# Two scans with the last layers beside them: where TensorE's products of the last layers stand in a slot

## The chip, the cores and the metric

The kernel runs as one program on the 8 cores of one Trainium2 chip. Each core works on 2 of the 16 batches, without exchange between cores. The metric is the device time of the slowest core in microseconds. Before the change it was 699.63 us as the median of three runs (699.06 to 700.69).

## The reference

Input x is (16, 128, 256): 16 batches, 128 time steps, 256 features. The reference goes through two layers:

- x = x + attention(attention(x)): two attention blocks over the 128 time steps.
- x = x + FFN(oscillator(x)): a coupled oscillator is stepped through time with RK4. Each of the 128 steps has four sub-steps, and each sub-step needs `tanh(q) @ coupling.T` with a 256 x 256 matrix. Its 128 states q go through a gated FFN (256 to 768 to 256).
- x = x + attention(GRU(x)): a GRU cell runs through the 128 steps, `r = sigmoid(i_r + h_r)`, `z = sigmoid(i_z + h_z)`, `n = tanh(i_n + r * h_n)`, `h = (1 - z) * n + z * h`, where h_r, h_z, h_n are three products of h with 256 x 256 matrices. Behind it stands linear attention in two chunks of 64 steps, with 16 heads and decay.
- x = x + FFN(conv(x)): a causal convolution over 16 taps and a quantised gated FFN (256 to 704 to 256).

Both scans are sequential: the oscillator's 512 sub-steps one after the other, the cell's 128 steps one after the other. The cell's input of a step needs the gated FFN's output of that step, and the linear attention's first half needs the cell's first 64 steps only.

## The kernel before, in words

`attention_stage` computes the first line. `scan_stage` computes everything else, in *slots*. A slot is one RK4 sub-step of the oscillator; the function `timeline` goes through `now` from 0 to S + LAG = 135 and through i = 0, 1, 2, 3, and the slot is 4 * now + i. Every engine has its own queue, written out in the order of this loop, and meets the others by semaphores only. In slot 4 * now + i stand:

- *osc*: the oscillator's sub-step. ScalarE takes the tanh of the state (L1399). VectorE takes the rest that bf16 loses of it (`tanh_rest`, L1700). TensorE forms the coupling product as 12 small matrix products of 128 x 128 with two columns (L1501), the last four of which wait for the rest. VectorE evaluates the polynomial part by a scan instruction (`polynomials`, L1712), then adds the coupling (`state`, L1725, or L1722 in the last sub-step). Every four steps, TensorE adds the drive into the same bank ahead (`fill`, L1491, three products).
- *cell*: the GRU cell's step, LAG = 7 steps behind. TensorE forms the r products in i = 0, the n products in i = 1, the z products in i = 2 (L1520, 12 each), nothing in i = 3. ScalarE takes the tanh of r in i = 1 (L1460), of n in i = 2 (L1464), of z in i = 3 (L1467). VectorE does the reset (L1763) in i = 2 at once behind `tanh_rest` and ahead of the oscillator's scan; it waits for the n products of the slot before. Behind the scan come the oscillator's third value (L1745), the candidate (L1769), and the state. In i = 3 come the difference (L1774) and behind the state the update (L1779), in the next i = 0 the new hidden state (L1751) and its bf16 rest (L1757).
- *gated*: the FFN of the first layers for four time steps at a time, spread over 12 slots behind them; TensorE's share is a fixed count of products per slot (`TILE_SLOTS`: 12, 12, 12, 12, 0, 0, 12, 12, 0, 6, 12, 24), the lines L1590, L1606, L1619, L1629.
- *beside*: the last layers of the first 64 steps (`last_layers`, half 0). Each engine's part of it is a generator that yields the slot of its next instruction, and a table `slots` says which that is. `beside(slot)` issues all that is planned for the slot. The stretch is slots 288 to 522. Beyond slot 539 (`END`), the second 64 steps follow at once.

In slots from 512 on there is no osc any more: the cell has its last steps alone.

The table is made by `slots_beside`, a planner that follows chains of dependent steps. A step is put `gaps.get((before, engine), 1)` slots behind the one before it, by the pair of engines, and then moved on to the next slot that isn't `taken`. For TensorE a slot is taken where the gated FFN has products (the slots 0, 1, 2, 6, 9, 10, 11 of each 16 are taken, where slots 3 and 7 with 12 products are not). So TensorE's products of the last layers stand in slots 3, 4, 5, 7, 8, 12, 13, 14, 15 of 16. Such a group is, for example, four products for queries and keys (L2122), one of 256 columns for the values' projection (L2134), four small ones for scores (L2148 and L2149), six small ones for scores times values (L2169), two transposes of x3 (L2213) or a pair with 352 columns for gate and up (L2236), pairs with 256 for down (L2264).

`timeline(osc, cell, gated, early, late)` calls `early` behind osc and ahead of cell, and `late` at the slot's end. ScalarE's queue has the last layers as `early`, GpSimd's has them as `late`, VectorE has a loop of its own, with the last layers' step first in the slot. TensorE's had them as `late`:

```
            beside = both_halves(layers["tensor"], pe)
            timeline(osc, cell, gated, nothing, beside)
            beside(END)
```

Of the kernel before, what the change touches and what calls it, by code (L numbers as in the profile page):

```python
# [1027 lines left out]
def slots_beside(first):  # L1028

    slots = {}

    gaps = {("pe", "dve"): 2, ("pool", "dve"): 2, ("dve", "pe"): 0, ("act", "pe"): 0}

    busy = {at for at, matmuls in TILE_SLOTS.items() if matmuls > (12 if at % 4 == 3 else 0)}


    tight = {at for at in range(4 * TILE) if at % 4 == 0}  # L1040
    tight_for_wide = tight | {3, 6, 10}
    wide = ("gate_up_scaled", "gate_by_up", "h_steps", "decayed")

    def taken(engine, name, slot):
        if engine == "pe":
            return slot % 4 < 2 if slot >= 4 * S else slot % (4 * TILE) in busy
        return engine == "dve" and slot % (4 * TILE) in (tight_for_wide if name[0] in wide else tight)

    def place(engine, names, slot, before):
        for name in names:  # L1050
            if before:
                slot += gaps.get((before, engine), 1)
            while taken(engine, name, slot):
                slot += 1
            for one in name if isinstance(name, list) else [name]:
                slots[one] = slot
            before = engine
        return slot, before

    def chain(start, *links):  # L1060
        at = start
        for engine, *names in links:
            at = place(engine, names, *at)
        return at

    at = chain((first, None), ("pool", "constants"), ("act", ("squares", 0, 0), ("squares", 0, 1)),
               ("dve", ("hn", 0, 0), ("hn", 0, 1), ("hn_mid", 0, 0), ("hn_mid", 0, 1)))
    split_at, pe_at = chain(at, ("dve", ("squares_mid", 0, 0), ("squares_mid", 0, 1))), at
    for n in range(8):
        if n >= 1 and slots["qk_split", n - 1] > pe_at[0]:  # L1070
            pe_at = (slots["qk_split", n - 1], "dve")
        pe_at = chain(pe_at, ("pe", ("qk", n)))
        act_at = chain(pe_at, ("act", ("qk_hi", n)))
        split_at = chain(max(act_at, split_at), ("dve", ("qk_split", n)))
    for n in range(2):
        pe_at = chain(max((slots["qk_split", 7], "dve"), pe_at), ("pe", ("sizes", 2 * n)))
        slots["sizes", 2 * n + 1] = slots["sizes", 2 * n]
    at = chain(max(pe_at, split_at), ("dve", ["size_q", "size_k"]))
    pe_at, at = at, chain(at, ("dve", ["inverse", "value_scale"]))
    for b in range(B):  # L1080
        pe_at = chain(pe_at, ("pe", *(("v", b, c, n) for c in range(2) for n in range(2))))
        at = pe_at = chain(max(at, pe_at), ("act", ("v_hi", b)), ("dve", ("v_split", b)))
    for u in range(4 * B):
        at = chain(at, ("pe", ("scores", u, 0), ("scores", u, 1)), ("dve", ("decayed", u), ("pr_mid", u)),
                   ("pe", ("values", u, 0), ("values", u, 1)))
    at = chain(at, ("dve", "on"), ("act", ("ss", 1), ("ss", 0)), ("dve", [("var", 0), ("var", 1)]), ("pool", "factor"),
               ("dve", "y"), ("pe", "y_turned"), ("act", "y_hi"), ("dve", "y_mid"), ("pe", ("proj", 0), ("proj", 1)),
               ("dve", ("x3", 0), ("x3", 1)))
    chain(at, ("act", "x_half"), ("pe", "x3_turned"), ("act", "x_t"))
    at = chain(at, ("dve", *(("conv", tap, c) for tap in range(TAPS) for c in range(2))), ("pe", "conv_turned"),  # L1090
               ("dve", ("x_steps", 0), [("x_steps", 1), ("x_steps", 2)], ("x_steps", 3), "xq"), ("pe", "xq_turned"), ("act", "xqt"))
    for n in range(GATE_PARTS):
        at = chain(at, ("pe", ("gate_up", n)), ("dve", ("gate_up_scaled", n)))
        if n < 2:
            chain(at, ("act", ("th", n)))
    at = chain(at, ("dve", ("gate_by_up", 0), ("gate_by_up", 1), *(("h_steps", n) for n in range(4)),
                           [("h_steps", n) for n in range(4, 6)], ("h_steps", 6), ("h_rounded", 0),
                           ("h_rounded", 1)), ("act", "hq"), ("dve", "second_hq"),
               ("pe", *(("hq_turned", n) for n in range(3))), ("act", ("hqt", 0), ("hqt", 2)), ("dve", ("hqt", 1)),
               ("pe", *(("down", n) for n in range(IC // 2))), ("dve", "scaled", "o"))  # L1100
    assert at[0] < 4 * (S + LAG)
    return slots
# [24 lines left out]
def scan_stage(nc, x1, hidden, tiles, ready, last, layers):  # L1127
# [25 lines left out]
    with ExitStack() as ctx:  # L1153
# [139 lines left out]
        def timeline(osc, cell, gated, early, late):  # L1293

            for now in range(S + LAG):
                for i in range(4):
                    if now < S:
                        osc(now, i)  # L1300
                    early(4 * now + i)
                    if now >= LAG:
                        cell(now - LAG, i)
                    for tile in range(TILES):
                        since = now - (tile + 1) * TILE
                        if 0 <= since < TILE_LAG:
                            gated(tile, 4 * since + i)
                    late(4 * now + i)

        def nothing(slot):  # L1310
            pass

        slots = slots_beside(4 * (HALF_STEPS + LAG + 1))

        END = 4 * (S + LAG)
        slots_after = defaultdict(lambda: END, slots_before_end(END))

        def both_halves(layer, *args):

            return in_slots(itertools.chain(layer(*args, 0, ps, slots), layer(*args, 1, ps, slots_after)))  # L1320
# [161 lines left out]
        def _(pe):  # L1482
# [165 lines left out]

            pe.wait_ge(prep, PREP)
            beside = both_halves(layers["tensor"], pe)  # L1650
            timeline(osc, cell, gated, nothing, beside)
            beside(END)

        @block.vector
# [1002 lines left out]
```

## Time and profile before

| | |
|---|---|
| median of 3 runs | 699.63 us |
| the profiled execution | 699.27 us |
| its span, slowest core | 697.2 us (other cores from 694.0) |
| TensorE busy | 599.6 us, 86% |
| VectorE busy | 515.9 us, 74% |
| ScalarE busy | 232.6 us, 33% |
| GpSimd busy | 347.8 us, 50% |
| chain that ended last | TensorE 60%, VectorE 11%, ScalarE 7% |

Busy time of TensorE is counted from a product's start to its modelled end, and a product of two columns lasts 0.17 us by it, though the next one starts 0.03 us later. So a share of busy time says little of how full the engine is; the starts in the timeline do. Times in the views are microseconds from the start of the span. A row of the timeline has the start, the length, engine, line and operation, and in brackets the idle time ahead and what ended it. Rows with x2 and more are merged.

### The profile page before, as it was taken

How to read it: one execution, taken by the hardware profiler on the slowest of the kernel's cores; microseconds unless marked ns; L12 is line 12 of the kernel's file. 1: busy time of each engine (PE TensorE's matmuls, PEld its weight loads, DVE VectorE, ACT ScalarE, POOL GpSimd, SP SyncE). 2: the span in 40 equal slices, each digit the busy share in tenths (PEclk: the TensorE clock that was granted, in tenths of full speed). 3: DMA queues.
4: the chain of work that ended last, by engine and by line, in shares of the span. 5: the costliest groups of instructions: out<-in, count | busy, mean ns of one | idle time of the engine just before them, and what ended most of it. 6: DMA issues, size and time to landing. Idle time of an engine off the chain costs nothing.

```text
span 697.2 us, 40786 instructions; the slowest of 8 cores (694.0 to 697.2 us)
## 1 busy us (share of the span) xinstructions
PE 599.6 (86%) x16006; PEld 521.3 (75%) x16006; DVE 515.9 (74%) x3352; ACT 232.6 (33%) x1122; POOL 347.8 (50%) x1372
## 2 busy tenths in 40 slices
PE   7899764688989889988888899999999988988773
PEld 3346543588888888888888889899999888888661
DVE  4564757878888877887777787777777899886745
ACT  2455242223535234423222334332233323332211
POOL 4579794544545444554444454445445455452310
PEclk9999855555555555555555555555555555555557
DMA  6940000000000000000000000000000000000000
GB/s 160 303 145 3 0 2 2 2 5 5 5 5 3 5 5 5 5 4 5 4 4 5 5 5 5 4 5 5 5 5 5 5 5 4 5 5 12 1 1 8
DMA packets 4724, 13.40 MB, mean 19 GB/s; under 512 B 946, under 2 KB 2290, under 8 KB 4404
## 3 DMA queue, kind: packets, MB, share of 16 engines
q1 hardware_dynamic: 4384, 10.60, 5.2%
q8 instruction: 126, 2.06, 1.2%
q14 instruction: 66, 0.54, 0.3%
q10 hardware_dynamic: 148, 0.20, 0.1%
HBM read 10.54 MB, written 0.26 MB: 15 GB/s over the span
## 4 chain that ended last, share of the span: by engine, by line
PE 60%; DVE 11%; ACT 7%; issue 5%; POOL 0%; DVEq 0%; POOLq 0%; ACTq 0%
PE s_ps L1501 28%; PE s_ps L1520 11%; ACT r_th L1399 6%; PE s_ps L1590 5%; PE s_ps L1629 4%; DVE r_later L1725 4%; PE s_ps L1606 2%; PE s_ps L2169 2%; DVE r_last_q L1722 2%; PE s_ps L1491 1%; PE s_ps L2122 1%; PE s_ps L2207 1%; ACT c_n L1464 1%; PE s_ps L1619 1%; PE s_ps L2148 1%
## 5 line engine op out<-in xcount | busy, mean ns | idle before, releaser
L1501 PE MATMUL s_ps<-r_th,w_c_mid 128*128 128x2 bf16 x2048 | 176.9, 170 | 45.5 <-ACT r_th L1399 45.0
L1501 PEld LDWEIGHTS s_ps<-r_th,w_c_mid 128*128 128x128 bf16 x2048 | 135.9, 104 | 72.5 <-ACT r_th L1399 65.7
L1501 PE MATMUL s_ps<-r_th,w_c_hi 128*128 128x2 bf16 x2048 | 166.7, 165 | 0.0
L1520 PE MATMUL s_ps<-hidden,w_hh_hi 128*128 128x2 bf16 x1536 | 145.5, 165 | 3.3 <-DVE hidden L1751 3.3
L1520 PE MATMUL s_ps<-hidden,w_hh_mid 128*128 128x2 bf16 x1536 | 145.3, 165 | 0.0
L1399 ACT ACTIVATE r_th<-r_later 128x4 f32<-128x4 f32 x384 | 79.9, 208 | 192.9 <-DVE r_later L1725 190.9
L1501 PEld LDWEIGHTS s_ps<-r_th,w_c_hi 128*128 128x128 bf16 x2048 | 141.4, 107 | 0.6
L1520 PE MATMUL s_ps<-c_h_mid,w_hh_hi 128*128 128x2 bf16 x1536 | 134.6, 165 | 0.0
L1342 POOL TENSOR_TENSOR r_scaled<-r_coef,r_later 128x8 f32<-128x8 f32 x384 | 78.7, 205 | 110.3 <-DVE r_later L1712 109.9
L1501 PE MATMUL s_ps<-r_th_mid,w_c_hi 128*128 128x2 bf16 x2048 | 126.5, 166 | 0.8 <-DVE r_th_mid L1700 0.3
L1520 PEld LDWEIGHTS s_ps<-hidden,w_hh_hi 128*128 128x128 bf16 x1536 | 122.0, 104 | 3.9 <-DVE hidden L1751 3.6
L1520 PEld LDWEIGHTS s_ps<-hidden,w_hh_mid 128*128 128x128 bf16 x1536 | 122.0, 104 | 0.1
L1700 DVE TENSOR_TENSOR r_th_mid<-r_th 128x4 bf16<-128x4 f32 x512 | 84.5, 165 | 49.4 <-ACT r_th L1399 44.0
L1520 PEld LDWEIGHTS s_ps<-c_h_mid,w_hh_hi 128*128 128x128 bf16 x1536 | 111.5, 104 | 0.1
L1725 DVE SCALAR_TENSOR_TENSOR r_later<-s_ps,r_later 128x16 f32<-128x16 f32 x384 | 67.1, 175 | 46.0 <-PE s_ps L1501 36.0
L1501 PEld LDWEIGHTS s_ps<-r_th_mid,w_c_hi 128*128 128x128 bf16 x2048 | 94.3, 104 | 2.2 <-DVE r_th_mid L1700 0.9
L1348 POOL TENSOR_TENSOR r_terms<-r_scaled,r_first 128x8 f32<-128x8 f32 x256 | 60.3, 236 | 37.2 <-POOL r_scaled L1342 0.4
L1338 POOL TENSOR_TENSOR r_terms<-r_coef,r_first 128x8 f32<-128x8 f32 x128 | 27.3, 213 | 78.1 <-DVE r_first L1738 78.0
L1712 DVE TENSOR_TENSOR_SCAN r_later<-r_later,r_terms 128x32 f32<-128x32 f32 x256 | 57.3, 224 | 3.4 <-POOL r_terms L1348 1.1
L1590 PE MATMUL s_ps<-r_first,w_w 128*128 128x8 bf16 x768 | 57.0, 176 | 0.0
L1590 PE MATMUL s_ps<-g_a_mid,w_w 128*128 128x8 bf16 x768 | 55.5, 167 | 0.0
L1399 ACT ACTIVATE r_th<-r_last_q 128x4 f32<-128x4 f32 x127 | 26.1, 205 | 85.2 <-DVE r_last_q L1722 85.1
(355 smaller groups left out, 1661.2 us busy)
## 6 DMA issues: line engine op xcount, KB each, us to landing
l_w<-in_w_gate_up SPq DMA_DIRECT2D x1, 1408.0 KB, 19.0
g_w_f<-in_gate_w SPq DMA_DIRECT2D x1, 768.0 KB, 7.3
g_w_f<-in_up_w SPq DMA_DIRECT2D x1, 768.0 KB, 9.3
g_w_f<-in_down_w SPq DMA_DIRECT2D x1, 768.0 KB, 10.9
g_ih<-in_w_ih SPq DMA_DIRECT2D x1, 768.0 KB, 12.9
c_w<-in_w_hh SPq DMA_DIRECT2D x1, 768.0 KB, 14.3
l_qkv<-in_w_qkv SPq DMA_DIRECT2D x1, 768.0 KB, 21.2
l_w<-in_w_down SPq DMA_DIRECT2D x1, 704.0 KB, 20.4
```

Source lines behind the costliest of these rows:

```text
L1338: TT(out, coef[:, i], h_i, ALU.mult).then_inc(terms_ready, 1)
L1342: TT(scaled[:], coef[:, i], h_i, ALU.mult).then_inc(scaled_ready, 1)
L1348: TT(out, scaled[:], third_pair[:] if i == 3 else pair(t, 0), ALU.add).then_inc(terms_ready, 1)
L1399: nc.scalar.activation(th[:], q, ACT.Tanh).then_inc(tanh_ready, 1)
L1501: return nc.tensor.matmul(out[:, n * B:(n + 1) * B], w[:, m, n * P:(n + 1) * P], x[:, m], start=False, stop=True, skip_group_check=True)
L1520: mm = nc.tensor.matmul(out, w[:, k, c * P:(c + 1) * P], x, start=False, stop=True, skip_group_check=True)
L1590: mm = nc.tensor.matmul(out[:, c].rearrange("p (s b) -> p s b", b=B), w[:, k, c * P:(c + 1) * P], x, start=c + k + n == 0, stop=True, skip ...
L1606: mm = nc.tensor.matmul(down_ps[:, n], down_w[:, c, n * P:(n + 1) * P], x[:, c, :], start=n == 0 and c == 0 and x is f_hi, stop=True, skip ...
L1629: nc.tensor.matmul(out.rearrange("p s b -> p (s b)"), w[:, k, c * P:(c + 1) * P], x, start=False, stop=True, skip_group_check=True)
L1700: TT(th_mid[:].rearrange("p (c b) -> p c b", c=2), th[:].rearrange("p (c b) -> p c b", c=2), th_hi, ALU.subtract).then_inc(mid_ready, 1)
L1712: nc.vector.tensor_tensor_scan(h_record(t, i + 1).rearrange("p w s -> p (w s)"), q_record(t, i).rearrange("p w s -> p (w s)"), terms_of(t, ...
L1725: STT(out=q_record(t, i + 1)[:, :, 1:STEPS:2], in0=field(t, i).unsqueeze(2).broadcast_to(spread), scalar=A[i], in1=total.unsqueeze(2).broa ...
```

## The change

Two edits. In the planner's table of gaps the entry for "a TensorE step behind a ScalarE step" (0 slots) goes, so that the default of 1 slot holds for it. In TensorE's queue the last layers' products change from the end of the slot to right behind the coupling products, in front of the cell's and the gated FFN's.

```diff
-    gaps = {("pe", "dve"): 2, ("pool", "dve"): 2, ("dve", "pe"): 0, ("act", "pe"): 0}
+    gaps = {("pe", "dve"): 2, ("pool", "dve"): 2, ("dve", "pe"): 0}
...
             beside = both_halves(layers["tensor"], pe)
-            timeline(osc, cell, gated, nothing, beside)
+            timeline(osc, cell, gated, beside, nothing)
             beside(END)
```

## Rows read from the trace of the kernel before

**Rows 1.** The head of the page.

```profile
span 697.2 us, 40786 instructions; the slowest of 8 cores (694.0 to 697.2 us)
```

**Rows 2.** Waits, 403 to 634 us: us in total, times, longest.

```profile
ACT r_th L1399 <- DVE r_later L1725: 83.0, 109, 1.1
```

**Rows 3.** Windows: us, then busy us of each engine, clock, DMA.

```profile
core 4: us, PE busy (x) PEld busy (x) DVE busy (x) ACT busy (x) POOL busy (x), PEclk, DMA share, GB/s
403.40:633.30 229.90, 216.85 (x6575) 202.85 (x6575) 184.72 (x1365) 73.79 (x427) 114.84 (x535) 0.50 0.02 5
```

**Rows 4.** Timeline, slot 418, ScalarE and VectorE.

```profile
538.02 0.21 ACT L1399 ACTIVATE r_th<-r_later 128x4 f32<-128x4 f32 x1 [0.35 <-DVE r_later L1725]
538.35 0.16 DVE L1763 SCALAR_TENSOR_TENSOR c_rn<-c_t_r,s_ps 128x4 f32<-128x4 f32 x1
...
538.80 0.17 DVE L1725 SCALAR_TENSOR_TENSOR r_later<-s_ps,r_later 128x16 f32<-128x16 f32 x1
539.01 0.21 ACT L1399 ACTIVATE r_th<-r_later 128x4 f32<-128x4 f32 x1
```

**Rows 5.** Timeline, slots 333 and 334, TensorE and VectorE.

```profile
450.15 0.17 PE L1520 MATMUL s_ps<-c_h_mid,w_hh_hi 128*128 128x2 bf16 x1
450.25 0.42 PE L2134 MATMUL s_ps<-l_block,t_hn_mid 128*64 128x256 bf16 x1
450.56 0.16 DVE L1763 SCALAR_TENSOR_TENSOR c_rn<-c_t_r,s_ps 128x4 f32<-128x4 f32 x1
450.60 0.18 PE L1501 MATMUL s_ps<-r_th,w_c_mid 128*128 128x2 bf16 x1
...
451.12 0.17 DVE L1725 SCALAR_TENSOR_TENSOR r_later<-s_ps,r_later 128x16 f32<-128x16 f32 x1
```

**Rows 6.** Timeline, TensorE, around two score groups.

```profile
460.36 0.46 PE L1606 MATMUL s_ps<-g_f_mid,w_w 128*128 128x8 bf16 x12
...
460.93 0.24 PE L2149 MATMUL s_ps<-t_q_both,t_k_mid 16*64 16x64 bf16 x1
461.10 0.18 PE L1501 MATMUL s_ps<-r_th,w_c_mid 128*128 128x2 bf16 x1
...
469.03 0.24 PE L2149 MATMUL s_ps<-t_q_both,t_k_mid 16*64 16x64 bf16 x1
469.20 0.23 PE L1491 MATMUL s_ps<-r_drive,l_ident 128*128 128x64 bf16 x1
```

**Rows 7.** Timeline, from the last coupling products to the state.

```profile
481.98 0.24 PE L1501 MATMUL s_ps<-r_th_mid,w_c_hi 128*128 128x2 bf16 x4
...
482.26 0.17 DVE L1725 SCALAR_TENSOR_TENSOR r_later<-s_ps,r_later 128x16 f32<-128x16 f32 x1 [0.18 <-PE s_ps L1501]
```

**Rows 8.** Timeline, slot 358, ScalarE and VectorE.

```profile
475.18 0.21 ACT L1399 ACTIVATE r_th<-r_later 128x4 f32<-128x4 f32 x1 [0.70 <-DVE r_later L1725]
475.60 0.14 DVE L1763 SCALAR_TENSOR_TENSOR c_rn<-c_t_r,s_ps 128x4 f32<-128x4 f32 x1
...
476.03 0.17 DVE L1725 SCALAR_TENSOR_TENSOR r_later<-s_ps,r_later 128x16 f32<-128x16 f32 x1
476.24 0.21 ACT L1399 ACTIVATE r_th<-r_later 128x4 f32<-128x4 f32 x1
```

**Rows 9.** Timeline: TensorE behind slot 428, ScalarE behind slot 478.

```profile
549.14 0.67 PE L2213 MATMUL s_ps<-l_ident_f,f_x_half 128*128 128x128 f32 x2
549.60 0.21 PE L1501 MATMUL s_ps<-r_th,w_c_mid 128*128 128x2 bf16 x1
...
599.41 0.21 ACT L1399 ACTIVATE r_th<-r_later 128x4 f32<-128x4 f32 x1
...
600.62 0.20 ACT L1399 ACTIVATE r_th<-r_last_q 128x4 f32<-128x4 f32 x1 [0.93 <-DVE r_last_q L1722]
```

**Rows 10.** Timeline, slots 514 to 516, VectorE and TensorE.

```profile
636.86 0.17 DVE L1751 SCALAR_TENSOR_TENSOR hidden<-c_e,c_n 128x4 f32<-128x4 f32 x1
...
637.30 0.59 PE L2264 MATMUL s_ps<-l_block,f_hqt 128*128 128x256 bf16 x2
637.68 0.21 PE L1520 MATMUL s_ps<-hidden,w_hh_hi 128*128 128x2 bf16 x1
```

## The prediction

> **What bounds the kernel.** First the page's head: the profiled execution took 699.27 us, 697.2 of them span [rows 1], so 2.1 lie around it. Then the waits of 403 to 634 us: the longest is ScalarE's tanh waiting for VectorE's state, 83.0 us in three of four slots [rows 2]. So the loop coupling products, state, tanh, coupling products sets the pace. Then the windows of the stretch in which the change acts, slots 288 to 511: 224 slots in 229.9 us, 1.026 each, with TensorE busy for 216.85 of them, so it is close behind, and its granted clock at 0.50 of full speed, the 1.2 GHz level [rows 3]. All times below are at that clock.
>
> A slot with nothing extra is read from the timeline: tanh to tanh 538.02 to 539.01, 0.99 us. In it the cell's reset starts at 538.35, the state at 538.80, the next tanh at 539.01 [rows 4]. A slot with last-layer products: the cell's last product starts at 450.15, the last layers' one at 450.25, the next coupling product at 450.60 [rows 5]. TensorE came late here: that slot is 1.08 long by its cell, 0.09 over the undisturbed 0.99. I counted 63 slots of the 224 with last-layer products by the planner's rules; in about 50 TensorE overruns by 0.05 to 0.3 us.
>
> **The change part by part.** Nothing is added and nothing removed: same products, same waits, same DMAs; queues of ScalarE, VectorE, GpSimd and SP keep their order, except for the planner's gap.
>
> *Edit 2, the order in TensorE's queue.* A slot was coupling, cell, gated FFN, last layers. It becomes coupling, last layers, cell, gated FFN. The sum of a slot stays (twelve products take 0.32, the row with x12 less the overlap of its last one, wherever they stand), unless a change of product shape costs more in the new place. Such a change does cost something: behind a 16-row score product the next full product starts 0.17 later (460.93 to 461.10), against 0.05 between score products. But behind the same product it is 0.17 as well when the drive products follow rather than the coupling (469.03 to 469.20) [rows 6]. So the price hangs on the shape left, not on who follows; I take 0 for it, and keep the other end as a rival.
>
> Do the moved products wait? Their inputs from VectorE in the same slot stand in VectorE's queue ahead of the tanh rest, for which the last four coupling products wait anyway. Those from ScalarE are the second edit. So no wait in front of the cell: 0.
>
> What becomes late is the cell's signal. Three cases by the slot's place i in its step:
> - i = 0 (18 slots) and i = 2 (7 slots): the r and z products feed ScalarE's cell tanhs, which are needed a slot later (r) or at the end of the next slot (z). By the working of the next case they would start 0.18 after the coupling's first product and end at 0.35, while the next step tanh comes at 0.73 (451.12 + 0.21 - 450.60) [rows 5]. Hidden: 0, with a gain nowhere; the other end is rival 1.
> - i = 3 (23 slots): there is no cell; the gated FFN's part is late by the moved group, and VectorE reads it only just ahead of the next slot's state, 0.5 in. 0.
> - i = 1 (15 slots): the n products are what VectorE's reset waits for in the next slot, and the reset stands in VectorE's queue right behind the tanh rest and *in front of* the scan, the third value, the candidate and the state. This is on the path.
>
> Price of the last case. Where TensorE is full up to the next coupling product, the cell now ends in front of it: in the example the last n product would start 0.03 ahead of 450.60, at 450.57. A signal from TensorE reaches VectorE 0.04 after a product's end (481.98 + 0.24, then 482.26) [rows 7], and a cell product lasts 0.17 [rows 5]: reset at 450.57 + 0.17 + 0.04 = 450.78, where it was at 450.56. From the reset to the state the queue is dense: 538.35 to 538.80 is 0.45, and where the reset was late of itself, 475.60 to 476.03 is 0.43 [rows 4, 8]. State at 450.78 + 0.44 = 451.22 instead of 451.12 [rows 5]: 0.10 later, and the tanh follows the state by 0.21 whatever happens (476.03 to 476.24) [rows 8]. So a slot of 0.99 becomes 1.09. Below: the queue could make up a little, as in [rows 8], where a reset 0.09 late (0.42 behind the tanh's start, 0.33 in [rows 4]) moved the state by 0.07 (0.85, 0.78); if the signal comes earlier than I think the price is 0.04. Above: 0.14, if the reset starts 0.04 later still.
>
> How many pay. Of the 15 slots with i = 1 that hold last-layer products:
> - in nine (333, 341, 365, 373, 389, 405, 413, 421, 485 by the planner's numbering) TensorE overruns and the next slot holds none: 8 x 0.10 + 0.06 for the ninth, whose next slot is already 1.02, = 0.86;
> - in four (309, 349, 381, 397) the next slot is long already, by its own last-layer products (three) or wide VectorE work (309): 0.04 together;
> - 477 holds two short transposes, and the cell still ends in time: 0; 509 holds three, 0.08 us shy of the full delay: 0.08.
> Sum 0.98. Ends by 0.04 and 0.14 a slot: 0.4 and 1.4.
>
> *Edit 1, the gap.* Without the entry a product that follows a ScalarE copy is planned a slot after it, not in the same slot. Going through the planner's chain only two products move, since elsewhere such a product's slot was taken, or a VectorE step stands between: the turning of x3 from 428 to 429 (its copy from 429 to 430), and the first gate and up product from 478 to 479. Nothing else of the chain moves, for the next step was held up by a taken slot anyway.
> - x3: the pair of transposes takes 0.46, with 0.34 for the coupling and 0.32 for the cell 1.12, 0.13 over the undisturbed 0.99 [rows 9]. Slot 428 loses that: -0.13. Slot 429 is at 1.02 now by other work, so it gains 0.10, and since it has i = 1 slot 430 pays its 0.10: together +0.07.
> - gate and up: the slot with the first pair is 1.21 long, tanh 599.41 to 600.62 [rows 9]. It falls to 0.99: -0.22. The pair itself is 1.21 - 0.34 - 0.32 = 0.55. Slot 479 has no cell (i = 3), but three drive products for the next four steps follow there, an estimate of 0.16 to 0.24 (3 x 64 columns at 1.2 GHz, and a change of shape): 0.34 + 0.55 + 0.20 = 1.09 against 0.99: +0.10. Together -0.12.
>
> *The tail, slots 512 to 539.* There is no coupling, the cell's own chain is the path, and three pairs of down products stand in its way, two of them (514, 518) in front of z. At 514 z's tanh comes 0.38 later (one pair, 637.30 to 637.68), so does the new hidden state: 636.86 becomes about 637.24, and its end 637.41. But the next cell's first product starts only at 637.68, as TensorE is full until then [rows 10]: 0. At 518 the pair is longer and TensorE less full; I estimate +0.1 from the same rows, with ends -0.1 and +0.4 (the whole pair on the path).
>
> *Half 1 of the last layers* stands behind slot 539 in both: 0.
>
> Sum: 0.98 + 0.07 - 0.12 + 0.10 = +1.03 us. The profiled execution's 699.27 would be 700.3. It lies 0.36 below the median of the three runs shown, 699.63, so I add to the median: **700.7 us**, +0.15%. The case's own range, by the ends: 0.4 + 0 - 0.2 - 0.1 = +0.1 to 1.4 + 0.1 + 0 + 0.4 = +1.9, so 699.7 to 701.5.
>
> **The rivals.**
> 1. *Slower: the r and z signals count too.* ScalarE is a queue like VectorE: a cell tanh that waits for late r or z products holds what stands behind it. It decides if the delay reaches past the next step's tanh or the hidden update. Price 0.10 for the 25 slots with i = 0 or 2, 2.5 us on top of 1.03: 703.2. For it: these signals come later by as much as the n signal. Against: the 0.38 us of room worked out above.
> 2. *Faster: the change of shape gets cheaper in front of the cell.* The coupling products' weight loads carry the wait for the tanh; the loads of the cell's n products carry none, so they could be under way during a score or value product. Products on part of the array stand in 40 slots by the planner: 8 of V, 16 of scores, 16 of values. Saved at most 0.12 each (0.17 less 0.05) [rows 6], 4.4 with some slots not overrunning that far: 699.63 + 1.03 - 4.4 = 696.3. Against: [rows 6], twice 0.17, although the wait was long met. The Trainium skill (TensorE: Matmul & The Clock Gate, Part 2) says that TensorE's queue pulls a weight load ahead of running products where the row groups don't conflict or a background buffer is the target, and by that rule 696.3 would come out; the rows of before don't show it for a product behind a smaller one.
> 3. *Nothing:* the reset's delay hides, since the state waits for the coupling products' own end and the signal may come earlier than the modelled ends say: +0.1, 699.7. For it: in [rows 4] the state was limited by the coupling's signal as well as by the queue, to about 0.02, so a small error in the signal's time decides much of the price.
> 4. *The edit doesn't do what it says*, as the gap moves only two products: that is in the sum.
>
> **How the numbers follow.** About 0.2% (1.4 us: 698.2 and 701.0) can be told from no change. Forecast 0.62, of which 0.47 lies below 701.0 and 0.15 above. Rival 1 0.10, rival 2 0.12, rival 3 0.14, something else 0.02, shared. Faster 0.13, the same 0.61, slower 0.26. The range leaves out rival 2 and half of rival 1, near 2 in 10: 698.4 to 702.4.
>
> **What would show it.** In VectorE's reset rows of slots behind the i = 1 slots: a wait for TensorE's cell products (none is listed before), the state 0.61 after the first coupling product instead of 0.51, the slot 1.09. Plain slots stay 0.99, the slots with last-layer products keep their length to 0.01. Slots 478 and 479 swap lengths. Wrong would be: slots with score or value products shorter by 0.1 (rival 2), ScalarE's step tanh queued behind a cell tanh (rival 1), or a wait of TensorE in front of the moved products.

## The result, and the profile after

The changed kernel takes 701.0 us as the median of 20 runs (699.12 to 701.88), the kernel before, run beside it, 699.51 (698.52 to 700.81). The ratio is 1.0016 with a 95% interval of 1.001 to 1.0023: slower by about 0.16%.

The head of the changed kernel's page:

```profile
span 699.4 us, 40785 instructions; the slowest of 8 cores (693.5 to 699.4 us)
```

The spans of single cores differ by 3.2 us before [rows 1] and 5.9 after, so 1 us can't be read from them. It can be read from a stretch in which all cores do the same. Measured on each core from the first coupling product of slot 288 to that of slot 511, and averaged over the 8 cores, it is 229.88 us before and 230.93 after: +1.05. The tail, from there to the last hidden state, is 17.37 and 17.30: -0.07. Together +0.98. Below, "the stretch" is always this one, and the length of a slot is the distance between the first coupling products of two slots, as the median of the 8 cores. From the first product of slot 288 to that of 511 are 223 slots, not the 224 that the prediction divides by, so a slot took 1.031 us on average before, not 1.026; no term of its sum uses that.

The windows of after, the answer to [rows 3], over the same slots (columns as there; on the slowest core alone the stretch is 229.93 before and 231.22 after):

```profile
403.30:634.50 231.20, 217.60 (x6568) 204.15 (x6569) 186.76 (x1365) 74.89 (x427) 115.27 (x535) 0.50 0.02 5
```

The same work at the same clock; only the time is longer. Where VectorE waits says why. The waits of 403 to 636 us after (columns as in [rows 2]):

```profile
ACT r_th L1399 <- DVE r_later L1725: 78.9, 112, 1.1
...
DVE r_later L1725 <- PE s_ps L1501: 13.9, 64, 0.4
DVE c_rn L1763 <- PE s_ps L1520: 1.3, 6, 0.2
```

and of 403 to 634 before:

```profile
DVE r_later L1725 <- PE s_ps L1501: 18.8, 86, 0.5
```

The state waits less often for the coupling products (64 times, not 86), and the reset (`c_rn`) has a row that didn't exist before: six waits for the cell's products (L1520). The view lists waits of more than 0.15 us only; in the timeline the reset starts 0.17 to 0.18 behind the first coupling product in 15 of the 16 slots that follow a slot with i = 1 and last-layer products. The sixteenth is 478: slot 477 holds two short transposes only, as the prediction says. VectorE is late by itself now, so its wait for the coupling is shorter. The example of [rows 5], slots 333 and 334, in the timeline after:

```profile
449.85 0.42 PE L2134 MATMUL s_ps<-l_block,t_hn_mid 128*64 128x256 bf16 x1
...
450.20 0.18 PE L1520 MATMUL s_ps<-hidden,w_hh_hi 128*128 128x2 bf16 x1
...
450.52 0.17 PE L1520 MATMUL s_ps<-c_h_mid,w_hh_hi 128*128 128x2 bf16 x1
...
450.54 0.17 PE L1501 MATMUL s_ps<-r_th,w_c_mid 128*128 128x2 bf16 x1
...
450.72 0.16 DVE L1763 SCALAR_TENSOR_TENSOR c_rn<-c_t_r,s_ps 128x4 f32<-128x4 f32 x1
450.80 0.23 DVE L1712 TENSOR_TENSOR_SCAN r_later<-r_later,r_terms 128x32 f32<-128x32 f32 x1
...
451.13 0.17 DVE L1725 SCALAR_TENSOR_TENSOR r_later<-s_ps,r_later 128x16 f32<-128x16 f32 x1
451.34 0.21 ACT L1399 ACTIVATE r_th<-r_later 128x4 f32<-128x4 f32 x1
```

The last layers' product stands in front of the cell's now, and the last n product starts 0.02 ahead of the coupling's first one. From that first coupling product on, the reset starts 0.18 later (450.72 - 450.54; before it started 0.04 ahead), the state 0.59 later (before 0.52), and the slot has become 1.056 long instead of 0.988.

By groups of slots, the stretch divides so (after minus before):

| | slots | us |
|---|---|---|
| slots behind an i = 1 slot with last-layer products, 382 and 430 among them | 15 | +0.97 |
| x3's turning, 428 and 429 | 2 | +0.02 |
| gate and up, 478 and 479 | 2 | -0.16 |
| all other slots with last-layer products | 57 | +0.74 |
| slots right behind those | 24 | -0.67 |
| the rest, 368 among it | 123 | +0.13 |

The fourth and fifth rows belong together: the order moves length over the border of two slots. The table says where time went, and not which edit took it there. That is read from experiments 2 to 4.

### The profile page after: what moved, and what is told of

Read it like the earlier page. It is cut to its first block, busy times and chain, and to the rows that moved or that the text cites. A ratio compares the mean times of both kernels' runs of the same rounds, so it can differ in the third digit from the quotient of the medians.

```text
span 699.4 us, 40785 instructions; the slowest of 8 cores (693.5 to 699.4 us)
## 1 busy us (share of the span) xinstructions
PE 602.6 (86%) x16006; PEld 524.4 (75%) x16006; DVE 517.8 (74%) x3352; ACT 233.9 (33%) x1122; POOL 348.6 (50%) x1372
## 4 chain that ended last, share of the span: by engine, by line
PE 60%; DVE 11%; ACT 8%; issue 5%; POOL 0%; DVEq 0%; POOLq 0%
PE s_ps L1501 28%; PE s_ps L1520 11%; ACT r_th L1399 6%; PE s_ps L1590 5%; PE s_ps L1629 4%; DVE r_later L1725 4%; PE s_ps L1606 2%; PE s_ps L2169 2%; DVE r_last_q L1722 2%; PE s_ps L1491 1%; PE s_ps L2207 1%; PE s_ps L2122 1%; ACT c_n L1464 1%; PE s_ps L1619 1%; PE s_ps L2148 1%
## 5 line engine op out<-in xcount | busy, mean ns | idle before, releaser
L1520 PE MATMUL s_ps<-hidden,w_hh_hi 128*128 128x2 bf16 x1536 | 146.7, 166 | 3.3 <-DVE hidden L1751 3.3
L1520 PE MATMUL s_ps<-hidden,w_hh_mid 128*128 128x2 bf16 x1536 | 145.3, 165 | 0.0
L1520 PE MATMUL s_ps<-c_h_mid,w_hh_hi 128*128 128x2 bf16 x1536 | 134.6, 165 | 0.0
L1520 PEld LDWEIGHTS s_ps<-hidden,w_hh_hi 128*128 128x128 bf16 x1536 | 122.9, 104 | 6.4 <-DVE hidden L1751 3.6
L1520 PEld LDWEIGHTS s_ps<-hidden,w_hh_mid 128*128 128x128 bf16 x1536 | 123.0, 105 | 0.3
L1520 PEld LDWEIGHTS s_ps<-c_h_mid,w_hh_hi 128*128 128x128 bf16 x1536 | 111.5, 104 | 0.0
```

The lines of the kernel that those rows point to most:

```text
L1520: mm = nc.tensor.matmul(out, w[:, k, c * P:(c + 1) * P], x, start=False, stop=True, skip_group_check=True)
```

## The experiments

Where an experiment has a single run, its time decides nothing; what it shows is read from the stretch and its slots. Before stood at 700.3 (first four experiments), 699.85 (next three) and 700.39 (last two).

**1. The order alone.** The changed kernel with the planner's old gap:

```diff
-    gaps = {("pe", "dve"): 2, ("pool", "dve"): 2, ("dve", "pe"): 0}
+    gaps = {("pe", "dve"): 2, ("pool", "dve"): 2, ("dve", "pe"): 0, ("act", "pe"): 0}
```

> Edit 2 alone: the last layers' products right behind the coupling products, the planner's gap as before. Slots 288 to 511 took 229.88 us before and 230.93 after (first coupling product to first coupling product, mean of the 8 cores). Theory A (VectorE's reset, which waits for the n products, carries the loss): all of the loss is in this edit. The 14 slots behind an i = 1 slot with last-layer products show the reset 0.18 after the first coupling product and are 0.07 longer where nothing else limits them. Slot 428's transposes find their copy ready (it ended 0.24 after the coupling's first product), the first gate and up product in slot 478 doesn't (0.5 after): TensorE idles 0.15 in front of the z products there and slot 478 rises from 1.20 to about 1.37. Stretch 231.1 to 231.3. Rival B (the loss comes with the two products that the gap moves): stretch back at 229.9 to 230.0.

One run: 701.56. The stretch is 231.09, +1.21 over before. The slots behind i = 1 have the lengths of the changed kernel (334, 342, 366: 1.056 to 1.057; 382: 1.354), so the order makes them. What missed is slot 478, expected at 1.37 for a wait in front of the cell. It is 1.246, against 1.203 before. The timeline of slots 477 and 478:

```profile
599.31 0.37 PE L2227 MATMUL s_ps<-l_ident,f_xq 128*128 128x128 bf16 x2
...
599.69 0.21 ACT L1399 ACTIVATE r_th<-r_later 128x4 f32<-128x4 f32 x1 [0.71 <-DVE r_later L1725]
...
599.81 0.36 ACT L2309 ACTIVATE f_xqt<-s_ps 128x256 bf16<-128x256 bf16 x1
...
599.96 0.19 PE L1501 MATMUL s_ps<-r_th,w_c_mid 128*128 128x2 bf16 x1
```

The products that ScalarE's copy (L2309) reads moved up in slot 477 with all the others. So the copy starts 0.15 ahead of slot 478's coupling products and is done before they are through. So the order brings no wait ahead of the cell; the other edit only moves work out of slots 428 and 478.

**2. The gap alone.** The kernel before with the new gap (the same line, the other way round). Its order in TensorE's queue is that of before.

> Edit 1 alone: the planner's gap of 1 slot, the last layers' products at the end of the slot as before. Theory A: no reset waits for TensorE, slots 428 and 429 exchange lengths (-0.13 and about +0.10 to +0.15), 430 stays 0.99, 478 and 479 together -0.15. Stretch 229.6 to 229.8 against 229.88 before, time 0.1 to 0.3 us under before, too little to tell by time. Rival B: stretch 230.9, like after.

699.18 against 700.3, ratio 0.9989 (0.998 to 0.9999). The stretch is 229.70, -0.18. Slots 428 and 429: -0.13 and +0.11; 478 and 479: -0.21 and +0.06. A neighbour, 431, lost 0.16 (more on it in experiment 3). The smaller edit is a gain.

**3. Late where it costs.** The changed kernel, with the last layers' products at the end of the slot where i = 1:

```diff
-            timeline(osc, cell, gated, beside, nothing)
+            timeline(osc, cell, gated, lambda s: s % 4 != 1 and beside(s), lambda s: s % 4 == 1 and beside(s))
```

> After, but in the slots with i = 1 the last layers' products stand at the slot's end as before; in i = 0, 2 and 3 they stand behind the coupling products. Theory A: the resets are back at 0.06 or ahead of the coupling, and what the 15 slots behind i = 1 had gained (0.97 us in sum) goes, with what hangs on it in slot 368. Stretch 229.8 to 230.0, ratio to before 0.9995 to 1.0005. Rival C (every moved group costs by being ahead of the cell or the gated FFN, by r and z signals too): only 15 of 63 groups are back, so the stretch stays at 230.6 to 230.8.

699.61 against 700.3, ratio 0.9987 (0.9977 to 0.9996): it beats both kernels. The stretch is 229.46, below the 229.8 to 230.0 expected. The slots behind i = 1 are back (334: 0.989; the 15 together +0.10 over before). What came on top is slot 396, 1.160 instead of 1.264. VectorE in it, here:

```profile
515.63 0.22 DVE L1712 TENSOR_TENSOR_SCAN r_later<-r_first,r_terms 128x32 f32<-128x32 f32 x1
516.02 0.16 DVE L1757 TENSOR_TENSOR c_h_mid<-hidden 128x4 bf16<-128x4 f32 x1 [0.16 <-issue]
```

The bf16 rest of the hidden state is late by a stall ("issue": it waited for nothing the profile shows), and the cell's r products need it. Before, TensorE stood idle for it and had the last layers' products to do afterwards; placed early, they fill the wait. The changed kernel has this gain too.

This experiment differs from the changed kernel only in the slots with i = 1, and the stretch differs by 1.47, more than the 15 slots behind them hold (0.87 of it). Slot 368 has 0.11 (experiments 6 and 7), and slot 431 has 0.18: 1.063 here, 1.245 in the changed kernel. It pays for the late reset by another path, through GpSimd. In the changed kernel:

```profile
552.25 0.21 POOL L1342 TENSOR_TENSOR r_scaled<-r_coef,r_later 128x8 f32<-128x8 f32 x1 [0.75 <-DVE r_later L1712]
552.89 0.21 POOL L1348 TENSOR_TENSOR r_terms<-r_scaled,r_third 128x8 f32<-128x8 f32 x1 [0.43 <-POOL r_scaled L1342]
...
553.20 0.23 DVE L1712 TENSOR_TENSOR_SCAN r_fourth<-r_later,r_terms 128x32 f32<-128x32 f32 x1 [0.31 <-POOL r_terms L1348]
```

and in experiment 3:

```profile
551.96 0.21 POOL L1348 TENSOR_TENSOR r_terms<-r_scaled,r_third 128x8 f32<-128x8 f32 x1 [0.43 <-POOL r_scaled L1342]
...
552.27 0.23 DVE L1712 TENSOR_TENSOR_SCAN r_fourth<-r_later,r_terms 128x32 f32<-128x32 f32 x1
```

GpSimd takes up the result of slot 430's scan and makes the terms of the next one. Slot 430 starts at 551.69 and 550.98, so the next scan is at 1.51 and 1.29 behind it. The late reset held the first scan by 0.22, and all of that reaches the second one, because GpSimd stands still for 0.43 in this slot in both kernels (0.14 in slots 334 and 366) and has nothing to make up from.

**4. Early only where it costs.** The same line with the two conditions exchanged.

> The complement: gap of after, last layers' products behind the coupling products in the slots with i = 1 alone, at the slot's end elsewhere. Theory A: the whole loss is back, less the 0.15 that the gap gives: stretch 230.7 to 230.9. Rival C: 15 of 63 groups, 229.9 to 230.1.

One run: 700.39. The stretch is 231.15, above the 230.7 to 230.9 expected, +1.27. The slots behind i = 1 give +0.93 of it. So the whole loss comes from the slots with i = 1, and 3 and 4 together leave nothing for the r and z signals.

With experiment 2 as the base, the three parts of the change add up (stretch, in us):

| | stretch | adds to the base |
|---|---|---|
| before | 229.88 | |
| gap alone (2), the base | 229.70 | (-0.18 to before) |
| gap, and early where i = 1 (4) | 231.15 | +1.45 |
| gap, and early where i = 0, 2, 3 (3) | 229.46 | -0.24 |
| all (the changed kernel) | 230.93 | +1.23, the two together 1.21 |

So the order costs 1.45 in the slots with i = 1 and gains 0.24 in all others, about half of it in slot 396.

**5. The reset behind the scan.** If the loss is that the late reset holds the scan, putting it behind the scan must give it back:

```diff
+                    if now < S and (i % 2 == 0 or wide):
+                        polynomials(now, i)
                     if t >= 0 and i == 2:
                         reset(t)
                     if now < S:
-                        if i % 2 == 0 or wide:
-                            polynomials(now, i)
                         if i == 2:
```

> After, but VectorE's reset stands behind the oscillator's scan instead of in front of it (i = 2 slots); TensorE's order is that of after. Theory A: the wait for the n products (0.18 after the first coupling product) now holds back only the reset, the candidate and the third value, while the scan runs in its place; the state falls back to 0.51 to 0.54 and the slots behind i = 1 to 0.99 to 1.01. Plain slots unchanged at 0.99. Stretch 229.9 to 230.2 against 230.93 of after. Rival D (the state is late because the coupling products themselves come late or take longer behind a full queue of TensorE): no change, 230.8 to 231.0.

701.22 against 699.85, ratio 1.0017 (1.0008 to 1.0026): a miss. The stretch is 230.55, not 229.9 to 230.2. The part asked about came: the slots behind i = 1 fell by 1.07 against the changed kernel, the plain ones of them to 0.968, below before. But it was lost again in i = 2 slots where the reset had never been late. In slots 294, 346 and 438, for example, the scan starts 0.19 to 0.25 behind the coupling's first product whichever stands first, as it waits for GpSimd's terms. So ahead of it the reset was free, and behind it it pushes the state 0.06 later (in 438 from 0.61 to 0.67). Of the 41 i = 2 slots with no such reset 21 grew, by 0.01 to 0.06, 1.03 in all; slots 431 and 368 fell by 0.37 together, which leaves the 0.69 that the expectation of experiment 8 speaks of. Ahead of slot 288 it cost 0.67 more.

**6 and 7. All of VectorE's instructions shifted.** 382 costs 0.27 rather than 0.07. In it VectorE stalls without a wait. To see whether that is bound to the instruction, 60 small memsets went into VectorE's queue ahead of the scans, in the changed kernel (6) and in the kernel before (7):

```diff
-            nc.vector.memset(lowest_q[:], -CLAMP).then_inc(prep, 1)
+            [nc.vector.memset(padding[:, n:n + 1], 0.0) for n in range(60)]; nc.vector.memset(lowest_q[:], -CLAMP).then_inc(prep, 1)
```

> After with 60 small memsets of a tile that nobody reads at the head of VectorE's scan part, so that everything behind stands 60 instructions further in VectorE's program. It asks for slots 382 (+0.27 against before) and 368 (+0.10), which rose more than the 0.07 of the others. Theory E (VectorE has stalls without any wait at fixed places of its program, and in 382 one falls between the late reset and the state): 382 is back at 1.09 to 1.10, 368 under 1.0, and other slots take the stalls; the other slots behind i = 1 stay at 1.055. Stretch 230.4 to 231.2. Rival F (382 and 368 are long by what is issued in them): both stay at 1.36 and 1.25.

> The kernel before with the same 60 memsets. Under theory E 368 falls from 1.14 to 0.99 and 396 from 1.26 to 1.14, and the difference of the stretch between e6 and this one is the loss with the stalls elsewhere: 0.5 to 1.0 us. Rival F: 368 stays 1.14, difference 1.05 as without the memsets.

One run each: 706.65 and 704.24; the scans also start later, by 2.6 and 1.6 us, which the stretch does not hold. It is 232.37 and 231.57, so the change costs 0.80 here. Slots, in us:

| slot | before | after | 7: before, shifted | 6: after, shifted |
|---|---|---|---|---|
| 366 | 0.988 | 1.056 | 0.987 | 1.057 |
| 368 | 1.143 | 1.248 | 0.989 | 0.988 |
| 382 | 1.089 | 1.355 | 1.078 | 1.073 |
| 396 | 1.264 | 1.160 | 1.140 | 1.160 |

Slot 382 of the changed kernel:

```profile
501.20 0.17 PE L1501 MATMUL s_ps<-r_th,w_c_mid 128*128 128x2 bf16 x1
...
501.38 0.16 DVE L1763 SCALAR_TENSOR_TENSOR c_rn<-c_t_r,s_ps 128x4 f32<-128x4 f32 x1 [0.22 <-PE s_ps L1520]
501.46 0.22 DVE L1712 TENSOR_TENSOR_SCAN r_later<-r_later,r_terms 128x32 f32<-128x32 f32 x1
501.93 0.17 DVE L1745 SCALAR_TENSOR_TENSOR r_third<-r_later,r_run_third 128x8 f32<-128x8 f32 x1 [0.25 <-issue]
...
502.08 0.17 DVE L1725 SCALAR_TENSOR_TENSOR r_later<-s_ps,r_later 128x16 f32<-128x16 f32 x1
```

of the kernel before:

```profile
500.62 0.16 DVE L1763 SCALAR_TENSOR_TENSOR c_rn<-c_t_r,s_ps 128x4 f32<-128x4 f32 x1
500.72 0.23 DVE L1712 TENSOR_TENSOR_SCAN r_later<-r_later,r_terms 128x32 f32<-128x32 f32 x1
501.18 0.17 DVE L1745 SCALAR_TENSOR_TENSOR r_third<-r_later,r_run_third 128x8 f32<-128x8 f32 x1 [0.23 <-issue]
...
501.33 0.17 DVE L1725 SCALAR_TENSOR_TENSOR r_later<-s_ps,r_later 128x16 f32<-128x16 f32 x1
```

and of the changed kernel shifted, where the coupling's first product starts at 505.34:

```profile
505.52 0.16 DVE L1763 SCALAR_TENSOR_TENSOR c_rn<-c_t_r,s_ps 128x4 f32<-128x4 f32 x1 [0.22 <-PE s_ps L1520]
505.60 0.22 DVE L1712 TENSOR_TENSOR_SCAN r_later<-r_later,r_terms 128x32 f32<-128x32 f32 x1
505.74 0.14 DVE L1745 SCALAR_TENSOR_TENSOR r_third<-r_later,r_run_third 128x8 f32<-128x8 f32 x1
...
505.93 0.17 DVE L1725 SCALAR_TENSOR_TENSOR r_later<-s_ps,r_later 128x16 f32<-128x16 f32 x1
```

The third value stalls at L1745 both before and after. Before, the slot is long by its own products and covers the stall but for 0.01 (1.089, and 1.078 without it). After, the stall comes on top of the reset's delay, and the state starts 0.88 behind the coupling (502.08 - 501.20). With the instructions shifted the reset is late as ever, the stall is gone from this place, and the state is at 0.59 (505.93 - 505.34). So the stall sits at a place of the queue, not in an instruction, and 0.27 is delay plus a stall uncovered. Slot 368 is of the same kind: VectorE stalls at the update (`c_e`) in 367, before and after, and is back at 0.99 in both shifted kernels. The 0.11 that it pays after comes with the late reset too, as it is absent in experiments 3 and 8.

**8. The reset behind the scan only where it is late.** Experiment 5 for the slots behind i = 1 slots with last-layer products, the rest as in the changed kernel (`behind` is the set of those i = 1 slots by the planner's table):

```diff
+                    swap = now < S and 4 * now + i - 1 in behind
-                    if t >= 0 and i == 2:
+                    if t >= 0 and i == 2 and not swap:
                         reset(t)
-                    if now < S:
-                        if i % 2 == 0 or wide:
-                            polynomials(now, i)
-                        if i == 2:
-                            third(now)
+                    if now < S and (i % 2 == 0 or wide):
+                        polynomials(now, i)
+                    if t >= 0 and i == 2 and swap: reset(t)
+                    if now < S and i == 2: third(now)
```

> After, with VectorE's reset behind the scan only in the slots that follow an i = 1 slot with last-layer products. With the reset moved in all steps, the slots behind i = 1 fell by 1.07 us in sum, the plain ones rose by 0.69. Theory A: here the first stays and the second goes: stretch 229.8 to 230.0 (after 230.93, before 229.88), slots ahead of 288 as in after (293.5), time at the level of before, ratio 0.998 to 1.001. Rival G (the plain slots pay for the candidate that comes late for another engine, which would be hit here too): stretch 230.3 or more.

699.35 against 700.39, ratio 0.9988 (0.9979 to 0.9997): it beats both as well. The stretch is 229.64, a little under the 229.8 to 230.0 expected; the slots behind i = 1 fell by 1.06 against the changed kernel, 431 by 0.26, 368 by 0.11, the plain ones stayed. Slot 334:

```profile
451.24 0.23 DVE L1712 TENSOR_TENSOR_SCAN r_later<-r_later,r_terms 128x32 f32<-128x32 f32 x1
451.48 0.16 DVE L1763 SCALAR_TENSOR_TENSOR c_rn<-c_t_r,s_ps 128x4 f32<-128x4 f32 x1
...
451.80 0.18 DVE L1725 SCALAR_TENSOR_TENSOR r_later<-s_ps,r_later 128x16 f32<-128x16 f32 x1
```

The coupling's first product starts at 451.30: the reset is at 0.18 as in the changed kernel, but the state at 0.50, and the slot 0.969. The products stand where the change put them, the signal is as late, and the loss is gone: it was the place of the waiting reset in VectorE's queue.

**9. Experiment 3 with 12 memsets.** By then the stalls' places were known, and a shift by 12 was expected to put harmless instructions under them.

> The kernel of e3 (last layers' products late in i = 1 slots) with 12 memsets at the head of VectorE's scan part. VectorE's stalls without a wait stand 128 records of its program apart in each trace so far (records 59 and 187 of 256) and stayed there under 60 memsets. Theory E: the same places here, so the instructions hit are those 12 records ahead of e3's, slot 382 loses its part and the stretch changes by up to 1 us either way; by counting the hits between tanh rest and state, -0.4: 229.1 (e3 229.46). Rival F (the stalls belong to instructions, not places): same slots as in e3, 229.4 to 229.5.

One run: 700.16. The stretch is 230.54, a miss: 1.08 more than experiment 3 where 0.4 less was expected. Slot 368 fell to 0.990 as forecast, but 366, 479 and others grew by 0.17 to 0.31 each. Two stalls of it:

```profile
514.73 0.23 DVE L1712 TENSOR_TENSOR_SCAN r_fourth<-r_later,r_terms 128x32 f32<-128x32 f32 x1 [0.35 <-issue]
...
573.04 0.16 DVE L1779 SCALAR_TENSOR_TENSOR c_e<-c_t_z,c_diff 128x4 f32<-128x4 f32 x1 [0.27 <-issue]
```

They come at the places in the queue that were forecast. What each costs there was forecast wrongly: the first of these, for one, holds the scan itself, by 0.35.

## Why the prediction came out as it did

The forecast was 700.7 us and +1.03 us. Measured: 701.0, which is 1.5 over the median of the kernel before (by the interval of the ratio 0.7 to 1.6), and +0.98 in the traces. The place of the loss and its mechanism are as forecast. That the sum fits within 0.05 is partly luck, as the parts by edit and place show:

| | forecast | measured |
|---|---|---|
| the gap | -0.15 | -0.18 |
| the order where i = 1 | +1.08 | +1.45 |
| the order where i = 0, 2, 3 | 0 | -0.24 |
| the tail | +0.10 | -0.07 |

The second row, 0.37 too small, is balanced by the third and fourth. (The parts sum to 0.96; they add up within 0.02.) Term by term:

- *Slots behind i = 1*: right in place and mechanism, confirmed by 3, 4 and 8; 0.98 forecast, 0.90 measured (slot 430 is counted under x3, as in the prediction). But the price of one was mis-sized. The reset at 0.18 is as worked out (450.57 + 0.17 + 0.04, against 450.60). From there to the state the prediction took 0.44, from slots in which the reset did not wait for TensorE; it is 0.41 (450.72 to 451.13). So a plain slot pays 0.067, not 0.10. The nine slots pay 0.57, not 0.86.
- What filled this sum up is *slot 382*, taken among the four that "are long already" at 0.04 together. It alone cost 0.266. The step that failed: a long slot was taken as cover for the delay, without asking what else it covered. It already covered a stall of 0.23 (6 and 7). The two errors cancel.
- *What hangs on the late scan elsewhere*: put at nothing. The prediction followed the reset's delay to the state only. Through GpSimd it costs 0.18 in slot 431, and at the stall in 367 it costs 0.11 in 368 (experiment 3). About 0.25 more of the 1.45 lies in small amounts in the i = 1 slots themselves and their neighbours; its cause stays open.
- *477 and 509*: 0 and 0.08 forecast; slot 478's change is that of the gap, 510 is +0.057.
- *x3*: 428 -0.132 (forecast -0.13), 429 +0.154 (+0.10), 430 +0.067 (+0.10): +0.09, forecast +0.07. ScalarE's tanh behind 428 and 429, after:

```profile
550.26 0.21 ACT L1399 ACTIVATE r_th<-r_later 128x4 f32<-128x4 f32 x1 [0.48 <-DVE r_later L1725]
551.25 0.21 ACT L1399 ACTIVATE r_th<-r_later 128x4 f32<-128x4 f32 x1 [0.70 <-DVE r_later L1725]
```

- *Gate and up*: 478 -0.215 (-0.22), 479 +0.059 (+0.10): -0.16, forecast -0.12. Where [rows 9] have 1.21 between two tanhs, after has 0.97, then 1.08:

```profile
600.61 0.21 ACT L1399 ACTIVATE r_th<-r_later 128x4 f32<-128x4 f32 x1
...
601.21 0.75 PE L2236 MATMUL s_ps<-l_block,f_xqt 128*128 128x352 bf16 x2
...
601.58 0.20 ACT L1399 ACTIVATE r_th<-r_last_q 128x4 f32<-128x4 f32 x1 [0.69 <-DVE r_last_q L1722]
...
602.66 0.21 ACT L1399 ACTIVATE r_th<-r_later 128x4 f32<-128x4 f32 x1 [0.88 <-DVE r_later L1725]
```

- *The order in the other slots*: forecast 0, measured -0.24. About half is slot 396, where the moved products fill a wait that VectorE's stall makes (experiment 3).
- *The tail*: forecast +0.10, measured -0.07. The update (`c_e`) waits for z's tanh now at 514 and 518, as expected:

```profile
638.25 0.16 DVE L1779 SCALAR_TENSOR_TENSOR c_e<-c_t_z,c_diff 128x4 f32<-128x4 f32 x1 [0.49 <-ACT c_t_z L1467]
...
640.93 0.16 DVE L1779 SCALAR_TENSOR_TENSOR c_e<-c_t_z,c_diff 128x4 f32<-128x4 f32 x1 [0.39 <-ACT c_t_z L1467]
```

  but the steps don't come later for it. At 518 the new hidden state is 0.30 later, counted from slot 511's first coupling product, and the next step's products only 0.06, as TensorE was busy until then before. Then the next step's reset comes 0.06 *earlier*. It waits neither for its products nor for the tanh, but for VectorE's own queue, in which the gated FFN's sum (`g_added`) and the last layers' steps stand ahead of it. Before:

```profile
640.26 0.17 DVE L1805 TENSOR_TENSOR g_added<-s_ps,s_cols 128x16 f32<-128x16 f32 x1 [0.27 <-PE s_ps L1606]
...
641.29 0.15 DVE L1763 SCALAR_TENSOR_TENSOR c_rn<-c_t_r,s_ps 128x4 f32<-128x4 f32 x1
```

  and after, with slot 511 at 634.78 rather than 633.58:

```profile
641.41 0.17 DVE L1805 TENSOR_TENSOR g_added<-s_ps,s_cols 128x16 f32<-128x16 f32 x1
...
642.43 0.15 DVE L1763 SCALAR_TENSOR_TENSOR c_rn<-c_t_r,s_ps 128x4 f32<-128x4 f32 x1
```

  From `g_added` to the reset it is 1.03 and 1.02. The step of the prediction that failed is the estimate for 518: it charged z's delay and took the cell's chain for the path up to the next step, where VectorE's queue is the path. The tail is 17.30 in experiment 3 too and 17.38 in 2 and 4, so the gain comes with the products moved where i = 0, 2, 3.

The signs that the prediction named: the reset's wait for the cell's products appeared; the state came at 0.59 rather than 0.61; a plain slot became 1.056, not 1.09.

*Rival 1* (r and z signals, 703.2) is out: in experiment 3 those slots keep the new order and cost nothing. *Rival 3* (nothing) is out by 1.056 against 0.988. *Rival 2* (the change of shape gets cheaper, 696.3) is out by the rows it named. TensorE after, slot 365 (i = 1), a score group with the n products behind it:

```profile
482.46 0.24 PE L2149 MATMUL s_ps<-t_q_both,t_k_mid 16*64 16x64 bf16 x1
482.63 0.19 PE L1520 MATMUL s_ps<-hidden,w_hh_hi 128*128 128x2 bf16 x1
482.68 0.17 PE L1520 MATMUL s_ps<-hidden,w_hh_mid 128*128 128x2 bf16 x1
```

From the last score product to the next full one it is 0.17, exactly as in [rows 6], though the n products' weight load carries no wait. In both kernels it is 0.17 behind each of the 16 score groups (0.18 once), 0.13 behind each of the 16 groups of scores times values and 0.35 behind each of the 8 values' projections. The Trainium skill (TensorE: Matmul & The Clock Gate, Part 2) has weight loads pulled ahead of running products where the row groups don't conflict or the background buffer is the target; by that the gap should have closed to about 0.05, and these rows don't show it for a full-array load behind a product of 16 rows.

## What to carry to other kernels

Moving filler work ahead of a product group delays that group's signal. What counts is not how much room the signal's consumer has, but what is queued behind that consumer: here a reset that could come late without loss (experiment 8) stood in front of the scan that VectorE's state and GpSimd both needed. Put the filler late only where such a consumer follows (experiment 3), or let the consumer wait behind the critical instruction only where it is late (experiment 8); moving the reset everywhere lost 1.03 us where it had been free (experiment 5). And before you call a long slot a cover, look for what it covers already.

## What the runs showed of the hardware

VectorE stalls at fixed places of its instruction queue. Counting all records of its queue, those of semaphores among them, from the first, every idle time above 0.05 us that the profile puts down to "issue" stands at a record that is 59 or 187 modulo 256 (in a few cases one later), so at multiples of 128 records from one another. That holds in all eleven traces, whatever instruction falls there: the third value in slot 382 before and after, another one with 12 or 60 instructions more ahead. Not each place shows a stall: in the stretch of the kernel before 7 of 16 do. Most stalls last 0.10 to 0.35 us. The Trainium skill (Runtime: NRT & Kernel Launch, Instruction fetch mechanics) says that an engine's instruction memory is refilled in blocks of 256 instructions and that crossing one is mostly hidden. The traces show a fetch at each half of that: they have the packets that fetch instructions, and behind 37 or 38 of VectorE's 38 places a packet of 8192 bytes on queue 14 starts 0.25 to 0.98 us later, in each of the eleven traces, where by their number fewer than one place in ten would have one by chance. So the places are those of the instruction fetch. Why VectorE stands still there is not shown: in the seven stalls of the stretch before, the packet starts 0.64 to 0.69 us behind the stalled instruction, so that instruction did not wait for this packet. And the stalls are hidden only where the queue has time to spare. With nothing changed but 60 memsets ahead of the scans the stretch grew by 1.69 us (229.88 to 231.57), with 12 in experiment 3 by 1.08. That is as much as the change itself, so a change of 0.1% in this kernel that adds or drops a VectorE instruction can be its places and nothing else. The change studied here leaves VectorE's queue the same length, and in the same order, so the places hold the same instructions in both kernels, which is why its +0.98 could be read from the slots.
